# Gathering routed rows in groups of two steps, with the recurrence begun at the first pair and filler products in the tail

### What is the reference?

```python
for e in range(N_EXPERTS):                      # 8 experts
    h = jax.nn.gelu(x_flat @ r_w1[e].T, approximate=False)
    routed_out = routed_out + h @ r_w2[e].T * gates_full[:, e:e + 1]
out = (shared_out + routed_out) / (N_SHARED + TOP_K)
...
def step(h, z_t):                               # z = x after the third block
    gate = jax.nn.sigmoid(h @ Wh.T + z_t @ Wz.T + b)
    h_new = jnp.tanh(h * leak + gate * z_t)
    return (h_new, h_new)
_, hs = jax.lax.scan(step, h_t, jnp.swapaxes(z, 0, 1))
x = x + jnp.swapaxes(hs, 0, 1)
```

### What was edited?

Gathers, mixes, turns and adds go in pairs of tiles, eight slots apart, and a tile now holds two steps of all 64 batches. For that, the table of slots and gates is turned once (`spread_table`, `turn_table`, `keep_table`). A pair is one group of four steps; its sum with x is written as z directly, with no copy on ScalarE. A segment's first group starts at slot 17 in place of 30. In the tail TensorE gets products whose result nobody reads (`keep_busy`).

```diff
-        START = 30
+        START = 17
...
-                copied, rounded, by_hi, by_lo = (-3, -3, -1, -1) if J % J_SEG == 0 else (-7, -5, -1, -1)
-                if slot == z + copied:
-                    ev.append(("copy", J))
-                if slot == z + rounded:
+                if slot == z - 3:
                     ev.append(("round", J))
-                if slot == z + by_hi:
-                    ev.append(("z_hi", J))
-                if slot == z + by_lo:
-                    ev.append(("z_lo", J))
+                if slot == z - 1:
+                    ev += [("z_hi", J), ("z_lo", J)]
...
-        PICK_AT = [4 + 2 * T for T in range(NGS)]
-        MIX_AT = [8 + 2 * T for T in range(NGS)]
+        PICK_AT = [4 + 8 * (T // 2) + 2 * (T % 2) for T in range(NGS)]
+        MIX_AT = [8 + 8 * (T // 2) + 2 * (T % 2) for T in range(NGS)]
...  (turns_at: q == 12 + 4 * p becomes 12 + 8 * p; adds_at: 13 + 4 * p becomes 13 + 8 * p)
+        SPREAD_AT, TABLE_AT, TABLE_KEPT_AT = 9, 11, 13
...  (pick and mix read slot_by_step and gate_by_step in place of slot_of and gate_at)
+            def spread_table():
+                dve.wait_ge(slots_ready, 2)
+                for r in range(2):
+                    dve.wait_ge(rows_saved[r], 16 * NT)
+                v = by_tile[:, :, :].rearrange("p c (s h) -> p h (c s)", h=NT)
+                dve.tensor_tensor(out=spread[:, :, :, :],
+                                  in0=v.unsqueeze(3).broadcast_to([P, NT, 4 * NSEG, NGS]),
+                                  in1=own_steps.unsqueeze(1).unsqueeze(1).broadcast_to([P, NT, 4 * NSEG, NGS]),
+                                  op=ALU.mult).then_inc(table_step, 1)
+
+            def keep_table():
+                dve.wait_ge(table_step, 2)
+                dve.tensor_scalar(slot_by_step[:, :, :].rearrange("p i g -> p (i g)"), PS[:, BC, 0:2 * NG], -1.0, None,
+                                  ALU.add).then_inc(table_step, 1)
+                dve.tensor_copy(gate_by_step[:, :, :].rearrange("p i g -> p (i g)"),
+                                PS[:, BC, 2 * NG:4 * NG]).then_inc(table_step, 1)
...
             def add_routed(s, p):
-                dve.wait_ge(mixed_turned, NGS // 2 * s + p + 1)
-                xs = xv[:, :, 2 * TB * p:2 * TB * (p + 1), ST * s:ST * (s + 1)]
-                dve.tensor_tensor(out=xs, in0=PS[:, BC, :].rearrange("p (k b t) -> p k b t", k=DH, t=ST), in1=xs,
-                                  op=ALU.add).then_inc(x_after_routed, 1)
+                J = J_SEG * s + p
+                dve.wait_ge(mixed_turned, J + 1)
+                wait(dve, row_added, NQ * (J - 1))
+                dve.tensor_tensor(out=z4s[:, J % 2], in0=PS[:, BC, :].rearrange("p (k t b) -> p k t b", k=DH, t=NQ),
+                                  in1=steps(J), op=ALU.add).then_inc(z_summed, 1)
...
+            def turn_table():
+                pe.wait_ge(table_step, 1)
+                for h in range(NT):
+                    last = pe.matmul(PS[:, BC, 0:4 * NG], to_steps[:, ST * (NT - 1 - h):ST * (NT - 1 - h) + P],
+                                     spread[:, h, :, :].rearrange("p c g -> p (c g)"), start=h == 0, stop=h == NT - 1)
+                last.then_inc(table_step, 1)
...  (turn_mixed writes its result in the order step, batch)
+            def keep_busy(n):
+                for _ in range(n):
+                    pe.matmul(PS[:, BH, :], wzh[:, 0, 0:P], rw1h[:, 0, 0:2 * FT], start=True, stop=True)
...
+                if slot == TABLE_AT:
+                    turn_table()
+                if slot == 4 * UNITS + 3:
+                    wait(pe, gelu_ready, UNITS)
+                    keep_busy(36)
                 for s, p in turns_at(slot):
                     turn_mixed(s, p)
+                    if slot > 4 * UNITS and p == 0:
+                        keep_busy(8)
                 for what, n in rec_events(slot):
                     if what == "step":
                         step_pe(n)
+                        if slot > 4 * UNITS + 3 and n < L - 1:
+                            keep_busy(2 if n % NQ == NQ - 1 else 4)
```

More of the change, by code:

```diff
@@ L45 @@
 AT_ONES, AT_THR, AT_BLK = P, 2 * P, 2 * P + NE
-ORDER = AT_BLK + NBS
+AT_PICK, AT_PART = AT_BLK + NBS, AT_BLK + NBS + 2 * (2 * NT - 1) * TB
+ORDER = AT_PART + NGS
 def layered_blocks_kernel(nc, xt_in, xs_in, tz_in, small_in, wr_in, l0w_in, wst_in, whT_in, order_in, out):
@@ L93, in layered_blocks_kernel @@
                 part = sb("part", [P, NG, NE], f32, o3)
-                later = sb("later", [P, NG], f32, o3)
                 both = sb("both", [P, NG], f32, o3)
-                sooner = sb("sooner", [P, NG], f32, o3)
                 passed = sb("passed", [1, NSEG, NBS, NE], f32, o3)
@@ L148, in layered_blocks_kernel @@
             rowbuf = sb("rowbuf", [P, 2, 2, D], f32, o)
+        with ExitStack() as o:
+            spread = sb("spread", [P, NT, 4 * NSEG, NGS], f32, o)
         step_place = sb("step_place", [P, 8 * D])
@@ L174, in layered_blocks_kernel @@
             slot_of = sb("slot_of", [P, 2, NG], i32, o)
-            gate_at = sb("gate_at", [P, 2, NG], f32, o)
+            by_tile = sb("by_tile", [P, 4, NG], f32, o)
+            later, sooner, gate_at = by_tile[:, 0, :], by_tile[:, 1, :], by_tile[:, 2:4, :]
+            slot_by_step = sb("slot_by_step", [P, 2, NG], i32, o)
+            gate_by_step = sb("gate_by_step", [P, 2, NG], f32, o)
             expert = sb("expert", [1, NSEG, NBT], i32, o)
@@ L197, in layered_blocks_kernel @@
         blk_no = order[0:1, AT_BLK:AT_BLK + NBS]
+        to_steps = order[:, AT_PICK:AT_PART]
+        own_steps = order[:, AT_PART:AT_PART + NGS]
         x_rows = nc.dram_tensor("x_rows", (NG, P, D), f32, kind="Internal").ap()
@@ L324, in layered_blocks_kernel @@
         mixed_turned = sem("mixed_turned")
-        x_after_routed = sem("x_after_routed")
-        z_copied = sem("z_copied")
+        table_step = sem("table_step")
+        z_summed = sem("z_summed")
         z_rounded = sem("z_rounded")
@@ L456, in turns_at @@
             s, q = seg_slot(slot)
-            return [(s, p) for p in range(NGS // 2) if 0 <= s < NSEG and q == 12 + 4 * p]
+            return [(s, p) for p in range(NGS // 2) if 0 <= s < NSEG and q == 12 + 8 * p]
         def adds_at(slot):
             s, q = seg_slot(slot)
-            return [(s, p) for p in range(NGS // 2) if 0 <= s < NSEG and q == 13 + 4 * p]
+            return [(s, p) for p in range(NGS // 2) if 0 <= s < NSEG and q == 13 + 8 * p]
         def sends_at(slot):
@@ L753, in pick @@
                         pool.wait_ge(layer2_done, SHC * NT)
+                        pool.wait_ge(table_step, 4)
                 wait(pool, rows_mixed, g - NCG + 1)
@@ L756, in pick @@
                     pool.indirect_dma_start(out=picked[:, q, i, :], out_offset=None, in_=sorted_y[s][:, :],
-                                            in_offset=bass.IndirectOffsetOnAxis(ap=slot_of[:, i, g:g + 1], axis=0))\
+                                            in_offset=bass.IndirectOffsetOnAxis(ap=slot_by_step[:, i, g:g + 1], axis=0))\
                         .then_inc(y_picked[q], 16)
@@ L917, in round_gelu @@
                 act.activation(gh[:, U % 2, :, 0:n], src[:, :, 0:n], ACT.Copy).then_inc(gelu_rounded, 1)
[L919 to L928, removed]
             def round_z(J):
                 z4 = z4s[:, J % 2]
-                wait(act, z_copied, J + 1)
+                wait(act, z_summed, J + 1)
                 wait(act, z_product, J)
@@ L970, in _ @@
                 for what, n in rec_events(slot):
-                    if what == "copy":
-                        copy_z(n)
                     if what == "round":
@@ L1198, in sort_dve @@
                     prev()
-                    dve.tensor_reduce(out=later[:, :], in_=place[:, :, :], op=ALU.max, axis=AX.X)
+                    dve.tensor_reduce(out=later, in_=place[:, :, :], op=ALU.max, axis=AX.X)
                     step(dve.tensor_reduce(out=both[:, :], in_=place[:, :, :], op=ALU.add, axis=AX.X))
                     prev()
-                    dve.tensor_scalar(slot_of[:, 0, :], later[:, :], -1.0, None, ALU.add)
-                    step(dve.tensor_tensor(out=sooner[:, :], in0=both[:, :], in1=later[:, :], op=ALU.subtract))
+                    dve.tensor_scalar(slot_of[:, 0, :], later, -1.0, None, ALU.add)
+                    step(dve.tensor_tensor(out=sooner, in0=both[:, :], in1=later, op=ALU.subtract))
                     prev()
-                    dve.tensor_scalar(slot_of[:, 1, :], sooner[:, :], -1.0, None, ALU.add).then_inc(slots_ready, 1)
+                    dve.tensor_scalar(slot_of[:, 1, :], sooner, -1.0, None, ALU.add).then_inc(slots_ready, 1)
                 if third == 2:
@@ L1216, in sort_dve @@
                     step(dve.tensor_tensor(out=part[:, :, :], in0=place[:, :, :],
-                                           in1=later[:, :].unsqueeze(2).broadcast_to([P, NG, NE]), op=ALU.is_equal))
```

(22 more changed lines are left out.)

### What does the profiler show before the change?

The page is one execution under the profiler, slowest core; times in us unless marked ns, Lnnn a source line. Parts: engine busy times, 40 slices in busy tenths (PEclk is TensorE's granted clock), DMA queues, the critical chain, the costliest instruction groups (busy, mean ns, idle before and its releaser), DMA issues.

```text
span 891.6 us, 14824 instructions
## 1 busy us (share of the span) xinstructions
PE 755.8 (85%) x5102; PEld 667.8 (75%) x5102; DVE 591.7 (66%) x1090; ACT 433.4 (49%) x867; POOL 373.4 (42%) x397
## 2 busy tenths in 40 slices
PE   6868478899999999999987959959999999975576
PEld 6836266788888888887866849858999999975475
DVE  2368947988788787878895815536668668655332
ACT  2378615555655555564723214424654664652343
POOL 2593334434333333333373456774245236127222
PEclk9989858999999999999998969989999999995555
DMA  9950096000000000000000247955246236213000
GB/s 366 410 226 2 0 322 244 0 25 1 5 21 1 24 1 24 0 25 1 31 1 24 89 142 238 289 190 165 89 124 186 96 99 204 90 66 103 15 24 25
DMA packets 64248, 88.91 MB, mean 100 GB/s; under 512 B 5552, under 2 KB 53680, under 8 KB 64176
## 3 DMA queue, kind: packets, MB, share of 16 engines
q1 hardware_dynamic: 57744, 71.00, 23.2%
q0 software_dynamic: 6144, 16.79, 6.1%
q10 hardware_dynamic: 288, 0.17, 0.1%
HBM read 47.05 MB, written 40.89 MB: 99 GB/s over the span
## 4 chain that ended last, share of the span: by engine, by line
PE 52%; DVE 13%; issue 12%; POOL 11%; ACT 7%; DMA 4%; SPq 1%; DVEq 0%; ACTq 0%; POOLq 0%
PE PS L1336 12%; PE PS L1337 11%; PE PS L1338 11%; PE PS L1622 6%; POOL sorted_x L742 6%; POOL picked L756 4%; DMA Tz<-in_tz_dram 2%; DVE hlo L1117 1%; PE PS L1604 1%; PE PS L1545 1%; PE PS L1613 1%; DMA picked<-sorted_y,slot_of 1%; ACT th L941 1%; DVE uz L1278 1%; PE PS L1362 1%
## 5 line engine op out<-in xcount | busy, mean ns | idle before, releaser
L1336 PE MATMUL PS<-xh,w13h 128*128 128x512 f32 x256 | 105.6, 413 | 8.0 <-DVE xl L1124 5.4
L1337 PE MATMUL PS<-xl,w13h 128*128 128x512 f32 x256 | 104.2, 407 | 0.0
L1338 PE MATMUL PS<-xh,w13l 128*128 128x512 f32 x256 | 103.3, 403 | 0.0
L1622 PE MATMUL PS<-hid,whT 128*128 128x64 f32 x512 | 84.1, 319 | 20.2 <-ACT hid L949 20.1
L1622 PEld LDWEIGHTS PS<-hid,whT 128*128 128x128 f32 x512 | 78.6, 234 | 25.2 <-ACT hid L949 24.7
L692 POOL TENSOR_TENSOR cnd<-cnd,gates 128x512 f32<-128x512 f32 x16 | 22.8, 1426 | 173.7 <-ACT cnd L854 173.7
L742 POOL DMA_INDIRECT sorted_x<-ring,slot_of x64 | 63.0, 984 | 55.8 <-DVE slot_of L1205 26.2
L774 POOL TENSOR_TENSOR o<-z,hid 128x128 f32<-128x128 f32 x64 | 32.0, 500 | 128.4 <-ACT hid L949 128.2
L873 ACT ACTIVATE hh<-hbuf 128x512 fp32r<-128x512 f32 x64 | 40.2, 629 | 93.3 <-DVE hbuf L1133 87.6
L1117 DVE TENSOR_TENSOR hlo<-hbuf,hh 128x512 fp32r<-128x512 f32 x64 | 53.9, 843 | 38.2 <-ACT hh L873 38.2
L1278 DVE SCALAR_TENSOR_TENSOR uz<-th,z 128x64 f32<-128x64 f32 x128 | 34.0, 265 | 58.8 <-ACT th L941 58.5
(11 more groups left out here) (210 smaller groups left out, 2320.2 us busy)
## 6 DMA issues: line engine op xcount, KB each, us to landing
sorted_x<-zero SPq DMA_DIRECT2D x4, 2944.0 KB, 19.8
rows_in<-sorted_x SPq DMA_DIRECT2D x44, 256.0 KB
sorted_y<-by SPq DMA_DIRECT2D x44, 256.0 KB, 2.6
w_raw<-in_wst_dram SPq DMA_DIRECT2D x10, 512.0 KB, 12.8
Xs<-in_xs_dram SPq DMA_DIRECT2D x8, 512.0 KB, 9.8
Tz<-in_tz_dram SPq DMA_DIRECT2D x8, 512.0 KB, 11.4
xT<-in_xt_dram SPq DMA_DIRECT2D x8, 512.0 KB, 12.2
x_rows<-rowbuf SPq DMA_DIRECT2D x16, 256.0 KB, 2.4
```

What stands on the lines that cost most here:

```text
L1336: pe.matmul(o, wh, bh, start=first, stop=False, **kw)
L1337: pe.matmul(o, wh, bl, start=False, stop=False, **kw)
L1338: return pe.matmul(o, wl, bh, start=False, stop=last, **kw)
L1622: last = pe.matmul(PS[:, BZ[m], t * B:(t + 1) * B], whT[:, k, m * P:(m + 1) * P], hid[:, k, :], start=False, stop=t == NQ - 1 and k == DH ...
```

### How fast was the old version?

| What | Value |
|---|---|
| median of 3 runs | 897.65 us (897.0 to 898.43) |
| profiled execution: its time, its span | 893.35 us, 891.6 us |
| mean granted TensorE clock over the span | 0.905 |
| TensorE busy | 755.8 us (85%) |
| VectorE, ScalarE, GpSimd busy | 591.7, 433.4, 373.4 us |
| recurrence products (L1622) | 512 instructions, 84.1 us |
| gathers (`picked`, L756) | 64 instructions, 62.6 us |

### What was expected?

TensorE bounds the kernel while units remain, then the recurrence at clock 0.50. An earlier start (13 us) and shorter groups (12 us), rounded to 28 us for copies and the full-clock gap, gave 869 us, range 856 to 885.

### Faster or slower?

The edit saved 2.5% of the run time.

The changed kernel takes 872.74 us (872.44 to 875.74), the kernel before in the same session 897.33 us: a ratio of 0.9751 with a 95% interval of 0.9715 to 0.9788. The profiled execution took 872.64 us, its span is 870.8 us.

The account below looks back on a forecast made before the run.

Parts of the forecast that it names:

- That the last segment starts earlier: Last segment: starting after two gathered tiles instead of eight puts its first step near 822 us, about 13 us gained.
- Why the old gap was long: Before the last segment's steps: they could not start until all eight tiles were gathered and mixed; data still awaited at 820.21.
- Whether the leftover steps were worth moving into the units: Units: six leftover steps of the third segment move in, about 6 us of TensorE time, partly filling gaps.
- That the fillers hold the clock: Tail: filler products keep TensorE busy most of each step and should hold the clock, bringing a step to about 2.0 us.
- The strongest way to a slower kernel: Tail: clock stays 0.50, four half-speed fillers (about 1.7 us) per step, gathers stall steps; near 901 us; chance of slower 0.05.
- The size of a group: Tail: four steps with input product fall from 13.7 to 8.7 us, taken as 9.5 with VectorE's waits; 38 us for four.
- the gain in the steps: Last segment's sixteen steps: from 50.4 us (835.58 to 885.93) to 38 us, a gain of 12.
- The copies on ScalarE: Tail: ACT copies gone, counted with the full-clock gap in rounding the total to 28 us; no separate size given.
- The rest of the sum: Total gain rounded to 28 us for the ACT copies gone and the gap before the first group at full clock.
- both main terms: Last segment: about 13 us from its earlier first step and 12 us from shorter groups of steps.
- the part for the gap: Gap before the first group also at full clock, counted with the ACT copies in rounding to 28 us; no separate size.

### Why was the prediction right, and where its terms were off?

The prediction said 869 us, in a range of 856 to 885, and the kernel takes 872.74 us against 897.33. The main cause is two gains of about equal worth, and each stands without the other. With the filler products left out, the changed kernel took 885.12 us, 10.4 under the 895.49 us of the kernel before beside it: that is the new order of the hand-over. With the fillers alone put into the kernel before, it took 886.50 us, 9.0 under it: that is TensorE's clock in the tail. Added up over the units, the gap after them and the sixteen steps, the new order alone gives 10.8 us, the fillers alone 9.8, and both together 21.8.

**That the last segment starts earlier: right, a little too large.** The prediction put its first step at 822 us, 13 us earlier; it came at 824.55 in place of 835.37, 10.8 us earlier. The gap between the last unit and that step went from 36.4 to 16.5 us, but the units themselves became 8.1 us longer, as had been reckoned (6 us for the moved steps, some 2 for the turned table). It is work: TensorE's busy time there rose from 235.9 to 246.1 us; 384 of the step's instructions stand in the units now, against 341 (43 times 0.105 is 4.5 us), an input product of 12 instructions at 0.12 us (1.4 us), and a 16-instruction product of the table (2.1 us).

**Why the old gap was long: right, but it is not the gathers alone.** The prediction held that the steps waited until all eight tiles were gathered and mixed. They did: in the kernel before, the rows of the last tile were awaited until 827.97 us, and the first step came at 835.37. But the number of gathers did not set this by itself. With six of the sixteen left out, the kernel before gained only 3.2 us there: its gathers stand in GpSimd's order between the output rows of the leftover steps, which that run shows 2.90 us apart, and a tile with both gathers takes as long (2.86 us).

**Whether the leftover steps were worth moving into the units: open.** With the pairs kept, fillers only after steps, and the whole hand-over put ten slots later, so that four steps stand behind the last unit again, the gap grew by 6.4 us but the units shrank by 13.6, from 269.8 to 256.2, and the kernel took 870.20 us. Only 3.4 us of that are products of the four steps. The rest goes with a wait, most of which the kernel before had as well: TensorE's routed products waited 9.6 us in it, 12.3 in the changed kernel and 0.6 in this one (here the steps in the units waited 8.3 us more in exchange). The longest part is where VectorE waits for the first gathered rows of all, ahead of work that the units need (9.56 us before, 8.03 in the changed kernel); the change added shorter ones (VectorE waits 2.24 us for rows that land at 674.36). That VectorE's wait causes TensorE's is a reading of the trace and was not isolated. So gathering later looks like a gain of its own, open to both orders; no run moved the steps without the gathers.

**That the fillers hold the clock: right.** TensorE's granted clock was 0.50 over the sixteen steps before and without fillers, and both took 52.9 us; with fillers it was 1.00 and they took 42.9 us. The Trainium skill ("TensorE: Matmul & The Clock Gate", section "What's actually happening") says that the throttled state is the default and that activity releases it. This case's trace agrees: with the fillers ahead of the first step left out, after a wait in which TensorE was busy 4.26 of 17.7 us, the clock was 0.60 in the first step, and 1.00 after it. The strongest way to a slower kernel that the prediction named, that the clock stays at 0.50 and the fillers then lie in the way, did not come about even with the clock down when the steps began.

**The size of a group: too small a figure.** The prediction took 9.5 us for four steps with their input product, 38 us for all. The first three took 11.2, 11.4 and 11.1 us. An undisturbed step is 2.24 us, not 2.0, and an undisturbed group so 9.8 us, not 8.7; and the gathers behind the steps cost 1.3 to 1.6 us a group, where 0.8 had been allowed. With one gather per tile in place of two for the last six tiles these groups took 9.87, 10.24 and 9.87 us, and the sixteen steps 39.2 us in place of 42.9. The timeline of VectorE in the changed kernel shows the wait (in brackets, idle before and its releaser):

```profile
839.29 0.35 DVE L1251 TENSOR_SCALAR mixed<-picked,gate_by_step 128x256 f32<-128x256 f32 x1 [0.96 <-DMA picked<-sorted_y,slot_by_step]
839.68 0.48 DVE L1254 SCALAR_TENSOR_TENSOR mixed<-picked,gate_by_step,mixed 128x256 f32<-128x256 f32 x1
840.08 0.28 DVE L1296 TENSOR_TENSOR hl<-hid,sc 128x128 f32<-128x128 f32 x1
840.40 0.23 DVE L1288 SCALAR_TENSOR_TENSOR uz<-th,z 128x64 f32<-128x64 f32 x1
```

The mixing waits 0.96 us for a gather to land, as the prediction had foreseen, and the gating of a step stands behind it. Part of the difference is VectorE's stand-still beside GpSimd, told at the end (up to 1.40 us with two gathers, 0.89 with one). A slip in the other direction made the miss smaller: the steps of the kernel before were counted to the row of the fifteenth of sixteen steps, at 885.93 us; the last ended at 888.72. So the gain in the steps, put at 12 us, came out at 10.0.

**The copies on ScalarE: worth about 0.3 us a group, and only at the full clock.** Without fillers the groups take 13.7 us in both orders, with the copies or without. In the kernel before with fillers alone a group took 10.7 us. The step beside the copying of z was 2.55 us long in place of 2.24; the one behind it was 2.91, but there VectorE's gating stood still beside GpSimd's splitting of z (0.89 us in place of 0.22), which the changed kernel has too. No run leaves out the copies alone.

**The rest of the sum: not found, and some luck.** The prediction rounded 13 and 12 up to 28 us, for the copies and for the full clock in the gap ahead of the first step. With the 44 fillers ahead of that step left out, gap and steps together took 59.5 us in place of 59.4, so the clock in the gap is worth nothing that shows. The stretches give 20.8 us between the two profiled executions, and the medians differ by 24.6 because the profiled execution of the kernel before was 4.0 us under its median. That the forecast lies within 4 us of the measured time is thus partly luck: both main terms were some 2 us too large, and of the 3 us added the part for the gap shows in no run.

### What carries over to other kernels?

When a serial tail leaves TensorE idle half the time, products that nobody reads can be worth as much as a shorter order; put them behind each step, where the engine would idle, and leave out those ahead of the chain until a run shows that they help. Before work is moved out of a tail into a full stretch, look at what the engines wait for there: a gather that is awaited too early holds up what stands behind it in its engine's order (VectorE stood 9.56 us at one such place in the kernel before, and 8.03 in the changed one). A faster chain uncovers what a slow one hid (here gathers, and copies and splitting of z, that cost nothing that showed at half clock), so a gain from the clock is to be reckoned with the neighbours' work beside it.

### What had not been expected of the hardware

The clock comes back within the first step: with no filler ahead of the steps it was 0.60 in that step and 1.00 from the second on, and the gap and the steps together took 59.5 us against 59.4 with 44 fillers ahead.

An elementwise operation of VectorE can stand still while GpSimd works. VectorE's timeline in the changed kernel:

```profile
833.59 1.40 DVE L1288 SCALAR_TENSOR_TENSOR uz<-th,z 128x64 f32<-128x64 f32 x1 [0.75 <-ACT th L933]
...
835.24 0.21 DVE L1288 SCALAR_TENSOR_TENSOR uz<-th,z 128x64 f32<-128x64 f32 x1
```

and GpSimd's:

```profile
833.61 1.29 POOL L767 TENSOR_TENSOR z4l<-z,z4h 128x512 fp32r<-128x512 f32 x1
```

The gating took 1.40 us in place of 0.21 and ended just after GpSimd's splitting of z. The Trainium skill ("SBUF — State Buffer", section "SBUF: two separate sides") states that VectorE with two SBUF inputs and a GpSimd operation that reads SBUF share one pair of ports, which one of them holds for its whole instruction. The trace agrees with it, once in each of the groups that split the next z: 1.40, 1.38 and 0.88 us. In the kernel before with fillers the same gating took 0.89 us; in the changed kernel without fillers, where the splitting had nearly ended when the gating began, none took more than 0.23. No run took the splitting away.
